# Attention, quantised linear layer and two layer norms on one core: weighted sums in three turns instead of five, side work moved to other slots and engines

### What is the reference?

```python
def attention(x, Wq_down, Wk_down, Wv_down, Wq_up_c, Wq_up_e, Wk_up_c, Wk_up_e, Wv_up, Wc):
    H, L, DH = 16, 64, 8
    q_lat = (x @ Wq_down).reshape(b, t, H, L)                # k_lat, v_lat the same way
    q_c = jnp.einsum('bthl,ld->bhtd', q_lat, Wq_up_c)        # q_e, k_c, k_e, v the same way
    q = jnp.concatenate([q_c, _apply_rope(q_e, cos, sin)], axis=-1)
    k = jnp.concatenate([k_c, _apply_rope(k_e, cos, sin)], axis=-1)
    scores = jnp.einsum('bhqd,bhkd->bhqk', q, k) * DH ** -0.5
    att = jax.nn.softmax(jnp.where(causal, scores, -jnp.inf), axis=-1)
    y = jnp.einsum('bhqk,bhkd->bhqd', att, v)
    return y.transpose(0, 2, 1, 3).reshape(b, t, c) @ Wc

def linear(x, weight, bias):
    # each block of 32: scale = max|.| / 7.5, values rounded to the fp6 e2m3 grid
    xd, wd = mx_quantised(x), mx_quantised(weight)
    return xd @ wd.T + bias

x = layernorm(x + attention(x, ...))        # x: (8, 512, 128) f32
out = layernorm(x + linear(x, weight, bias))
```

### Which lines change?

- The weighted sums of a group come in three turns (slots 0, 3, 6) instead of five; key block 0 is one matmul of 512 columns per head instead of two of 256, key block 1 one of 384 instead of 256 and 128. The columns are the same in sum.
- The uses of `misc` are spread differently over the slots; the values' projection moves from group 2 to group 3, and what reads each use moves with it.
- The first layer norm's scaling (`x1`) moves from VectorE to ScalarE, four instructions in slots 0 to 3 of group 2. GpSimd computes `shift` for this norm too, in slot 9 of group 1.
- The linear layer's weight is quantised on VectorE after the first two batches' splits into parts instead of ahead of them.

```diff
--- before.py
+++ after.py
@@ -60,10 +60,10 @@
 
 def misc_uses():
 
-    return [(0, 1, "xqT"), (0, 3, "ffn"), (0, 5, "mT"), (0, 7, "projE"), (0, 10, "oT"),
-            (1, 1, "yT"), (1, 3, "attn"), (1, 5, "mT"), (1, 7, "projC"),
-            (2, 2, "projR"), (2, 5, "mT"), (2, 7, "v"), (2, 10, "oT"),
-            (3, 3, "mT")]
+    return [(0, 1, "xqT"), (0, 3, "mT"), (0, 5, "ffn"), (0, 7, "projE"), (0, 10, "oT"),
+            (1, 1, "yT"), (1, 3, "mT"), (1, 5, "attn"), (1, 7, "projC"),
+            (2, 1, "projR"), (2, 3, "mT"), (2, 10, "oT"),
+            (3, 3, "mT"), (3, 6, "v")]
 
 
 def is_batch(b):
...
...
@@ -585,9 +585,8 @@
                 mm.then_inc(sk_ready, 1)
 
 
-            turns = {0: [(0, 0, 256)], 2: [(0, 256, 512)], 3: [(1, 128, 384)], 5: [(1, 384, 512), (3, 384, 512)],
-                     6: [(2, 256, 512)]}
-            cleared = {0: 2, 2: 2, 3: 2, 5: 3, 6: 4}
+            turns = {0: [(0, 0, 512)], 3: [(1, 128, 512)], 6: [(3, 384, 512), (2, 256, 512)]}
+            cleared = {0: 2, 3: 2, 6: 4}
 
             def weigh_values(n, g, s, b, par):
 
@@ -700,7 +699,7 @@
                 for g in range(GROUPS):
                     n = GROUPS * b + g
                     for s in range(SLOTS):
-                        if (g, s) == (2, 3) and is_later(b + 2):
+                        if (g, s) == (2, 2) and is_later(b + 2):
                             act.wait_ge(bank_ready["projR"], b + 3)
                             reached(act, e_sin_ready, b)
                             nc.scalar.activation(r_sb[:], misc[:], ACT.Copy).then_inc(bank_taken["projR"], 1)
@@ -709,7 +708,7 @@
                             reached(act, c_written, 16 * ROW_WRITES * (b + 1))
                             nc.scalar.activation(c_parts[par][:, 0, :], misc[:], ACT.Copy) \
                               .then_inc(c_hi_ready, 1)
-                        if (g, s) == (2, 8) and is_next(b + 1):
+                        if (g, s) == (3, 7) and is_next(b + 1):
                             act.wait_ge(bank_ready["v"], b + 2)
                             reached(act, o_ready, GROUPS * b)
                             spread_values(1 - par, misc)
@@ -722,12 +721,23 @@
 
                             t = s
                             if t == 0:
-                                act.wait_ge(shift_ready, b - 1)
+                                act.wait_ge(shift_ready[1], b - 1)
                                 act.wait_ge(out_free, b - 1)
                             ins = nc.scalar.activation(out_sb[:, t, :], r2[:, t, :], ACT.Identity,
-                                                       bias=shift[:, t:t + 1], scale=rstd[1][:, t:t + 1])
+                                                       bias=shift[1][:, t:t + 1], scale=rstd[1][:, t:t + 1])
                             if t == TB - 1:
                                 ins.then_inc(out_ready, 1)
+                        if g == 2 and s < TB and is_inner(b - 1):
+
+                            t = s
+                            if t == 0:
+                                act.wait_ge(shift_ready[0], b)
+                                reached(act, t_q_ready, b - 1)
+                                reached(act, x1b_ready, b - 1)
+                            ins = nc.scalar.activation(x1[:, t, :], r1[:, t, :], ACT.Identity,
+                                                       bias=shift[0][:, t:t + 1], scale=rstd[0][:, t:t + 1])
+                            if t == TB - 1:
+                                ins.then_inc(x1_ready, 1)
                         if is_later(b + 2):
 
                             cnt = b + 3
@@ -889,13 +899,13 @@
                             divide_by_sums(1, b - 1)
                         if (g, s) == (3, 0) and is_batch(b):
                             divide_by_sums(0, b)
-                        if (g, s) == (0, 4) and is_batch(b - 2):
+                        if (g, s) == (0, 6) and is_batch(b - 2):
                             dve.wait_ge(bank_ready["ffn"], b - 1)
                             dve.wait_ge(x1b_ready, b - 1)
                             nc.vector.tensor_tensor(r2[:, :, :].rearrange("p t c -> p (t c)"), misc[:],
                                                     x1b[:, :, :].rearrange("p t c -> p (t c)"), ALU.add) \
                               .then_inc(bank_taken["ffn"], 1)
-                        if (g, s) == (0, 6) and is_batch(b - 2):
+                        if (g, s) == (0, 7) and is_batch(b - 2):
                             dve.wait_ge(bank_taken["ffn"], b - 1)
                             ln_statistics(1, r2, b - 2)
                         if (g, s) == (1, 9) and is_later(b + 2):
@@ -909,26 +919,16 @@
                             nc.vector.tensor_tensor(e_cos[:], misc[:], cos_sb, ALU.mult) \
                               .then_inc(bank_taken["projE"], 1)
                         if is_inner(b - 1):
-                            if (g, s) == (1, 4):
+                            if (g, s) == (1, 6):
                                 dve.wait_ge(bank_ready["attn"], b)
                                 dve.wait_ge(x_res_loaded, 16 * b)
                                 reached(dve, x1_ready, b - 1)
                                 nc.vector.tensor_tensor(r1[:, :, :].rearrange("p t c -> p (t c)"), misc[:],
                                                         x_res[:, :, :].rearrange("p t c -> p (t c)"), ALU.add) \
                                   .then_inc(bank_taken["attn"], 1)
-                            if (g, s) == (1, 5):
+                            if (g, s) == (1, 7):
                                 dve.wait_ge(bank_taken["attn"], b)
                                 ln_statistics(0, r1, b - 1)
-                            if g == 2 and s in (2, 3):
-
-                                dve.wait_ge(ln_rstd[0], b)
-                                if s == 2:
-                                    reached(dve, x1b_ready, b - 1)
-                                for t in (0, 1) if s == 2 else (2, 3):
-                                    ins = nc.vector.tensor_scalar(x1[:, t, :], r1[:, t, :], mean_var[0][:, t, 0:1],
-                                                                  rstd[0][:, t:t + 1], ALU.subtract, ALU.mult)
-                                if s == 3:
-                                    ins.then_inc(x1_ready, 1)
                             if (g, s) == (2, 4):
                                 dve.wait_ge(x1_ready, b)
                                 reached(dve, xq_ready, b - 1)
@@ -969,10 +969,10 @@
                         if is_group(n + 2) and (s % 2 == 1 or s == 10):
                             query_max(n + 2, g, s // 2)
 
-            quantise_linear_weight()
             dve.wait_ge(w_loaded["rotary"], 16)
             first_parts(0)
             first_parts(1)
+            quantise_linear_weight()
             dve.wait_ge(ffn_wT_ready, 1)
             nc.vector.tensor_copy(ffn_wT[:], misc[:, 0:C]).then_inc(ffn_wT_sb, 1)
             all_steps(dve, step)
@@ -1123,6 +1123,16 @@
                 pool.wait_ge(ln_var_eps[i], count)
                 nc.gpsimd.tensor_tensor(rstd[i][:], var_eps[i][:], neg_half[:], ALU.pow) \
                   .then_inc(ln_rstd[i], 1)
+
+            def scale_and_shift(i, count):
+
+                reciprocal_std(i, count)
+                nc.gpsimd.tensor_scalar(neg_mean[i][:], mean_var[i][:, :, 0], -1.0, 0.0,
+                                        ALU.mult, ALU.add).then_inc(neg_mean_ready[i], 1)
+                pool.wait_ge(neg_mean_ready[i], count)
+                pool.wait_ge(ln_rstd[i], count)
+                nc.gpsimd.tensor_tensor(shift[i][:], neg_mean[i][:], rstd[i][:], ALU.mult) \
+                  .then_inc(shift_ready[i], 1)
 
             def step(b, par):
                 for g in range(GROUPS):
@@ -1182,20 +1192,14 @@
                             pool.wait_ge(e_mid_ready, b + 2)
                             nc.gpsimd.tensor_tensor(e_parts[1 - par][:, 2, :], e_rest[:], e_parts[1 - par][:, 1, :],
                                                     ALU.subtract).then_inc(e_parts_ready, 1)
-                        if (g, s) == (0, 8) and is_batch(b - 2):
+                        if (g, s) == (0, 9) and is_batch(b - 2):
                             pool.wait_ge(ln_mean_var[1], b - 1)
                             settle(pool, settled)
-                            reciprocal_std(1, b - 1)
-                            nc.gpsimd.tensor_scalar(neg_mean[:], mean_var[1][:, :, 0], -1.0, 0.0,
-                                                    ALU.mult, ALU.add).then_inc(neg_mean_ready, 1)
-                            pool.wait_ge(neg_mean_ready, b - 1)
-                            pool.wait_ge(ln_rstd[1], b - 1)
-                            nc.gpsimd.tensor_tensor(shift[:], neg_mean[:], rstd[1][:], ALU.mult) \
-                              .then_inc(shift_ready, 1)
-                        if (g, s) == (1, 7) and is_inner(b - 1):
```

(12 more changed lines are left out.)

### Where does the old version spend its time?

One profiled execution on the slowest core, in us unless ns is written; L12 is line 12 of the kernel. 1 busy time (PEld: TensorE's weight loads), 2 busy tenths in 40 slices (PEclk: granted clock), 3 DMA queues, 4 the chain that ended last, 5 costly groups with the idle time before them and its releaser, 6 DMA issues.

```text
span 434.0 us, 9079 instructions
## 1 busy us (share of the span) xinstructions
PE 368.8 (85%) x3317; PEld 200.3 (46%) x3371; DVE 332.1 (77%) x559; ACT 245.9 (57%) x469; POOL 226.7 (52%) x397
## 2 busy tenths in 40 slices
PE   7726996999898999899799998998989898998602
PEld 5413453545454555455355544454545454553402
DVE  8925774567798869987597789877997689776484
ACT  1220264776576667667475766666766675678300
POOL 9600133543468637764476455853676427548552
PEclk9865598999999999999899999999999999999965
DMA  8178147413742375326441564137512640001000
GB/s 246 34 174 201 70 103 175 93 52 87 182 99 51 75 167 117 87 59 142 95 103 48 144 154 98 51 83 172 113 54 70 150 102 25 3 3 52 2 24 24
DMA packets 31708, 41.06 MB, mean 95 GB/s; under 512 B 4128, under 2 KB 28064, under 8 KB 29504
## 3 DMA queue, kind: packets, MB, share of 16 engines
q1 hardware_dynamic: 30832, 39.69, 38.0%
q10 hardware_dynamic: 832, 0.79, 0.8%
HBM read 25.40 MB, written 14.68 MB: 92 GB/s over the span
## 4 chain that ended last, share of the span: by engine, by line
PE 58%; DVE 15%; DMA 10%; POOL 8%; issue 5%; ACT 3%; ACTq 0%; SPq 0%; POOLq 0%; DVEq 0%
PE o_ps L609 16%; PE sq_ps L558 14%; PE sk_ps L583 12%; DMA q_stack<-maxT 7%; DVE neg_max L865 5%; PE sq_ps L562 4%; PE misc L500 2%; POOL r_odd L1229 2%; ACT probs L763 2%; PE misc L532 2%; PE misc L523 2%; DMA k_rows<-e_parts 2%; PE misc L512 1%; DVE t_q L968 1%; POOL r_odd L1225 1%
## 5 line engine op out<-in xcount | busy, mean ns | idle before, releaser
L763 ACT ACTIVATE probs<-sk_ps 128x512 f32<-128x512 f32 x320 | 185.6, 596 | 102.6 <-PE sk_ps L583 87.2
L865 DVE TENSOR_REDUCE neg_max<-sq_ps 128x2 f32<-128x1024 f32 (+2 forms) x192 | 195.8, 1039 | 59.4 <-PE sq_ps L562 59.2
L558 PE MATMUL sq_ps<-k_stack,q_stack 72*128 72x512 bf16 (+3 forms) x512 | 120.5, 316 | 18.2 <-DVE neg_max L865 8.6
L583 PE MATMUL sk_ps<-q_stack,k_stack 128*128 128x128 bf16 (+3 forms) x479 | 107.1, 299 | 13.4 <-DMA q_stack<-maxT 10.9
L609 PE MATMUL o_ps<-probs,v_aug 128*32 128x256 f32 (+1 forms) x1536 | 103.0, 356 | 4.2 <-issue 2.3
L1157 POOL TENSOR_SCALAR_AFFINE_SELECT probs<-probs 128x512 f32<-128x512 f32 x64 | 41.2, 644 | 84.1 <-ACT probs L763 84.1
L558 PEld LDWEIGHTS sq_ps<-k_stack,q_stack 72*128 72x128 bf16 x512 | 47.7, 101 | 80.1 <-issue 35.4
L562 PE MATMUL sq_ps<-neg_mask,ident_bf 128*128 128x128 bf16 (+2 forms) x331 | 81.2, 245 | 0.0
L583 PEld LDWEIGHTS sk_ps<-q_stack,k_stack 128*128 128x128 bf16 x512 | 43.8, 98 | 51.6 <-issue 17.8
L609 PEld LDWEIGHTS o_ps<-probs,v_aug 128*32 128x32 f32 x1536 | 32.5, 109 | 40.1 <-issue 32.1
L1117 POOL TENSOR_SCALAR max_parts<-neg_max 128x16 bf16<-128x16 f32 x32 | 6.5, 204 | 70.2 <-DVE neg_max L865 69.9
(11 more groups left out here) (153 smaller groups left out, 426.5 us busy)
## 6 DMA issues: line engine op xcount, KB each, us to landing
k_stack<-k_rows SPq DMA_DIRECT2D x15, 576.0 KB
q_stack<-q_rows SPq DMA_DIRECT2D x45, 192.0 KB
k_rows<-c_parts SPq DMA_DIRECT2D x24, 192.0 KB, 3.3
k_rows<-e_parts SPq DMA_DIRECT2D x21, 192.0 KB, 3.1
xT<-in_xT_dram SPq DMA_DIRECT2D x8, 256.0 KB, 3.3
x_res<-in_x_dram SPq DMA_DIRECT2D x8, 256.0 KB, 3.0
out_dram<-out_sb SPq DMA_DIRECT2D x7, 256.0 KB, 3.7
probs<-in_downT_dram SPq DMA_DIRECT2D x3, 512.0 KB, 5.1
```

Of the source, the lines that this page charges most:

```text
L558: pe.matmul(bank[:, i * width:(i + 1) * width], q[0:STACK, h, qb * P:(qb + 1) * P], k[0:STACK, h, 0:width], start=(i == 0), stop=False, sk ...
L583: mm = pe.matmul(ps_t[:, col:col + T - kb * P], k[:, h, kb * P:(kb + 1) * P], q[:, h, kb * P:T], start=True, stop=True, skip_group_check=True)
L763: nc.scalar.activation(probs[g % 2][:, s // 2, half:half + T], sk_ps[s % 2][:], ACT.Exp, scale=SCALE).then_inc(exp_ready, 1)
L865: nc.vector.tensor_reduce(dst, src, AX.X, ALU.max, negate=True).then_inc(sq_taken, 1)
```

### What were the times without the change?

| what | value |
|---|---|
| time, median of 3 runs | 437.08 us (436.16 to 444.05) |
| profiled execution, its own time | 435.49 us |
| its span | 434.0 us |
| busy: TensorE (PE) | 368.8 us, 85% |
| busy: VectorE (DVE) | 332.1 us, 77% |
| busy: ScalarE (ACT) | 245.9 us, 57% |
| busy: GpSimd (POOL) | 226.7 us, 52% |
| mean granted TensorE clock | 0.933 |
| chain that ended last | PE 58%, DVE 15%, DMA 10%, POOL 8%, issue 5%, ACT 3% |
| L609, weighted sums, 1536 matmuls | 103.0 us busy |
| L928, first layer norm's scaling on VectorE, 28 times | 12.9 us busy, 521 ns each |
| L727, second layer norm's scaling on ScalarE, 28 times | 13.4 us busy, 489 ns each; 9.2 us of idle ahead of it, ended by GpSimd's `shift` |
| L763, the exponential, 320 times | 185.6 us busy, 596 ns each |

### Faster or slower?

Run time went down by 2.8%.

The changed kernel takes 422.93 us (421.74 to 425.21) beside 436.62 us of the kernel before on the same chip: a ratio of 0.9719, 95% interval 0.9682 to 0.9757.

What follows compares the result with a forecast made beforehand. TensorE was taken to bound groups 0 and 1, VectorE the end of group 1 through group 2. Seven steps saving 10 to 17 us, plus about 1.5 us at the start, gave 12 to 19 us less: 421 us, range 412 to 432.

Steps and rivals of the forecast that it cites:

- TensorE's turns: Weighted sums: entering and leaving a turn costs about 0.14 + 0.10 us; two fewer per group save 1.9 us a step.
- VectorE's scaling: First norm's scaling, group 2: about 4 us leave VectorE, not all coming back because TensorE then sets the pace.
- one sum for a step of 1.5 to 2.5 us: Steady steps: a step of 44 to 48 us falls by 1.5 to 2.5 us, 10 to 17 us over seven.
- TensorE works through groups 0 and 1 without a gap: Steady steps: in groups 0 and 1 the chain of waits is TensorE without a gap.
- The start: Kernel start: quantising the weight behind the splits moves them up by about 1.5 us, bounded by the projections.
- The rival: Group 2: ScalarE waits for GpSimd's shift, TensorE stalls 2 us or more each step; about 443 us, slower 0.04.

### Why the prediction held in its time and where its steps failed

**The main cause.** Three limits lay one behind another in the steps, and the change lifts all three: TensorE's turns (groups 0 and 1), VectorE's scaling of the first norm (group 2), and a DMA queue in which the row maxima of group 1 wait behind a load that group 0's order of work starts too late. The change took 422.93 us instead of 436.62 us (0.9719); of the 13.6 us between the profiled spans, 12.2 us lie in the five full steps. With any one of the three put back in the changed kernel the gain is gone: 0.9989 with five turns, 432 to 440 us beside 435 us with the scaling on VectorE, 1.006 with group 0's row maxima behind the linear layer. And none showed a gain alone: the turns 1.0064, the scaling 0.9997, all the new slots 1.0174. Turns and scaling together, in the old slots, gave 0.9878.

**TensorE's turns: the size was right, the use of it was not.** The prediction had 0.14 us for entering a turn and 0.10 us for leaving it, 1.9 us in a step with two turns fewer in each of four groups. The changed kernel with five turns again has steps of 45.7 us instead of 43.9 us. The trace shows the exit in the change too, 0.32 us for the first query matmul behind a turn and 0.22 us for the next of the same size. The Trainium skill, "TensorEngine Tiling (Array Packing)", section "Key Properties", says that changing the tiling mode drains TensorE; the turns use strips of 32 columns and their neighbours all 128, so the trace agrees, with some 0.24 us a turn. The type alone (f32 in the turns, bf16 around them) is not what costs: behind four f32 matmuls on all 128 columns, from 224.66 us of the profile after, the next key matmul takes 0.22 us, as it does behind its own kind. But the prediction took this saving to be a term that arrives by itself. With the turns alone, the key scores of group 2 came 1.2 us sooner in the step read and the next rounding 1.8 us later after them: VectorE's scaling with the gaps in it took 4.64 us of the chain, where the kernel before had about 3.2 us.

**VectorE's scaling: needed, but no term of its own.** The prediction counted about 4 us that leave group 2 and do not all come back. Alone the move gave a ratio of 0.9997, in the changed kernel its absence costs all. So the step that failed is to bring the two engines' savings into one sum for a step of 1.5 to 2.5 us as if each arrived by itself: they are conditions that have to hold together. Where both hold, in the old slots, the five steps took 221.5 us instead of 229.6 us, 1.6 us less each, and the change has 2.4 us.

**The third limit was not in the prediction.** It put nothing at the new slots. With group 0's row maxima transposed in slot 5 again, SyncE's load of the next batch's first half of heads issued 16.5 us after the step's last rounding instead of 14.1 us, the maxima of group 1 took 6.00 us of the chain, and the kernel took 434.97 us beside 434.18 us of the kernel before. The profile before had shown it: the transfer was 7% of the chain there and is 3% after. The rows that the prediction read, 225 to 275 us, cover the one of the five full steps in which the transfer is not on the chain. In the other four it is, by these lines of the chain before:

```profile
156.89 4.29 DMA q_stack<-maxT
202.07 5.95 DMA q_stack<-maxT
296.86 4.71 DMA q_stack<-maxT
342.25 4.42 DMA q_stack<-maxT
```

So the prediction's reading that TensorE works through groups 0 and 1 without a gap held for the step it looked at and not for the others. The Trainium skill, "DMA: Bandwidth & Descriptors", section "Queues, rings and completion order", says that each DMA engine consumes descriptors in ring order; the trace agrees in that the maxima's 12 KB land 8.8 us after the load's issue in this run, issued 2.8 us behind it, and 9.4 us after it in the kernel with turns and scaling in the old slots, issued 4.9 us behind it. Putting group 0's order back costs more (1.006) than leaving all slots as they were (0.9878), because the new slots also lengthen groups 2 and 3, by 1.1 us in the steps read; this explains part of the difference, and the rest stays open.

**The start: about the predicted size in the profiles, not shown in the times.** The prediction gave the moved quantisation 1.5 us. VectorE's last part for the first batch starts 0.7 us earlier (18.67 instead of 19.38 us), but the first row maxima come at 36.26 us instead of 36.22 us. Single starts scatter: in eleven profiles the first maxima come at 37.0 us in the mean where the weight is quantised first and at 35.8 us where it is quantised later. With the weight quantised first the changed kernel took 422.03 us (0.9678), no loss within an interval of some 6 us. The first stretch's 2.9 us goes with the new slots at least in part: it is back at 134.07 us, beside 133.06 us before and 130.15 us after, when group 0's order alone is put back.

**The rival did not come.** It was that ScalarE, waiting for GpSimd's shift, would hold up TensorE by 2 us or more in each step. ScalarE waits 4.6 us in seven steps for the first norm's shift and 9.5 us (9.2 before) for the second's, and the longest single wait of TensorE's weight loads for an exponential is 1.0 us; no step stalls by 2 us.

**The total agreed for a mixed reason.** 13.7 us less lies in the predicted 12 to 19 us, and 12.2 us in five steps is 2.4 us a step, inside the 1.5 to 2.5 us. In the step read, part of the saving of the two engines did not arrive (groups 2 and 3 are 19.3 us, where the kernel with turns and scaling in the old slots has 18.3 us), and the shorter wait for the maxima, which the prediction had not counted, made up for it (groups 0 and 1 are 24.6 us instead of 26.0 us). That the two came out near the forecast is luck.

### What carries over to other kernels?

Where a chain of waits changes engine within one period of a pipeline, shortening one engine can give nothing that the times show, and its trial alone is then no verdict on the edit: list every owner of the chain in a period, DMA queues too, and try the edits together as well as one by one. A small transfer that TensorE waits for should not stand behind a large load on the same queue; if it must, look at what holds back the large load, since that is where the order of work in an earlier group decides. When work moves off an engine for its length, check which neighbour on the chain takes its place.

### What did the runs show of the hardware that was not expected?

At the start of the kernel before, a VectorE instruction on four columns took 4.81 us, until GpSimd's eight memsets (7.16 us from 3.15 us) had ended; in the changed kernel, where GpSimd is idle by then, the same instruction takes 0.17 us. Before:

```profile
3.15 7.16 POOL L1100 MEMSET q_stack<- 128x1024 f32 x8
5.52 4.81 DVE L830 TENSOR_SCALAR mx_scale<-amax 128x4 f32<-128x4 f32 x1
```

After:

```profile
28.17 0.17 DVE L840 TENSOR_SCALAR mx_scale<-amax 128x4 f32<-128x4 f32 x1
```

The Trainium skill, "SBUF — State Buffer", section "Who interferes with whom", describes a port pair that VectorE's two-port modes and GpSimd take in turn, the other blocking; the two rows agree with that, though no row names the mode. Steady steps before show the same: VectorE's four scalings of the first norm took 1.11 us from 211.85 us, where GpSimd was idle beside them, and 2.07 to 3.06 us from 118.83, 164.02, 256.98 and 304.41 us, where it worked. A single one took between 334 and 1301 ns; ScalarE's takes 481 to 493 ns after. So part of what the move took off VectorE's chain was probably this wait; no run separates it.
